# Spare matmuls in TensorE's waits, an earlier weight setup and new engine orders in a fused four-layer graph network

## What was changed

A letter F is added to PE's strings: at each one PE runs two matmuls of 128 x 512 whose results nobody reads. There are 42 of them in the HEAD and 31 in the TAIL, none in the loop. The attention vectors of the first layer are loaded once (one partition, 8 KB) instead of being broadcast by DMA to 128 partitions; PE spreads them into PSUM with four matmuls against a row of ones. The head weights come in four DMAs, and the dot products are taken head by head, ahead of the masks. All fifteen strings are new; those of PE and DVE are shown, and POOL's and ACT's loop strings.

```diff
 HEAD = {
-    "pe": "AAAAAAAAAAAAXAABABBBBABBBBAAXBABXAAAAAAAASBAACBBBCBABBCCAXBCACBBACBAAAACCAAACCAAC",
-    "dve": "SSAASXASAASAAAXAASAAAAABBSBABBAABBABSAASAABBAAABBABBBAAABAACBBBBBAABABACACBCCXAACBCCBAAABABABCAAABCCCACXBB",
+    "pe": "SFFFFFFFFFAFAFFFFFFFFFFFFFFFFAAFFFAFFAAAAAAAAFABBABBAFFFBBBFAAFBBBAFXAAAAAAABAAFBBBBAABCACCCBCCBAAFXABBCBACABACACCXAAAAFCXFA",
+    "dve": "SSSAAASAASAAASAAAAAAABAABABBBABBSAAAAAAAABASABABABBBBABBCBBBABXASBACBCCAABCCCACBAXABBBABBACXAXBAABAABCCCAC",
...
 ORDER = {
-    "pe": "BABBDBCADBCDXCDBCBCACABCDBBDABDAACACACCAADAADCA",
-    "dve": "DCBABADBBDXBADDDBBDCCCCAACCBCAABBBDDABABDADABDACAABADCCCDCDBDA",
-    "act": "XBADBBCABDCBAACCBDABAADCABBADADCDAABCCCDAACAAAAAACBD",
-    "pool": "XACBBABBDCDAAAACA",
+    "pe": "BABBDCBADBCDCDBCBCACABDBCBDABDAACCAACCAADAAADCX",
+    "dve": "CDBBAABDBDBDADDBDBCCCCAAXCBACCABBDBDABABDADABDACABAADCDCCDBCDA",
+    "act": "BADCBBABDBCAACCBDABAADACBBADACADDABCCDAACCAAAAAABCXD",
+    "pool": "ABBCABBDXCDAAAAAC",
...
 TAIL = {
-    "pe": "BBBBADBCADBDBDCCACACDBCBBDADBAACACACAADCCAACDBBBDCBDBCDDCBCBCCDBBBCDCCDABCCCDDCDCCDCDDCCCDDCCDCCDCDDDDDDDDDD",
+    "pe": "BABBDCBACBCDDDBCBACADCBDABBACAABAADACCAACCDBCDFBBCDBCBDCDCBDCCBFDCDFBBBDFFFCCBCDCDFCFFFFCFFFDCCCDCCDDDDFCCCDFCCFFCDDFFDFDADDFFFFFDDFDFFFFDD",
...
+            def spare(tail, times):
+
+                if tail:
+                    RA.acquire(pe, groups, 0)
+                else:
+                    pe.wait_ge(pool_set, 10)
+                bank = RA.bank(0) if tail else RD.bank(0)
+                for n in range(times):
+                    if n:
+                        yield
+                    for k in range(2):
+                        te.matmul(bank.rearrange("p (a n) -> p a n", a=4), ident[:, :],
+                                  bc(ident[:, :].rearrange("p (a n) -> p a n", a=1), [P, 4, P]), start=True, stop=True)
...
             def setup():   # SP
-                sp.dma_start(raw_wh, io["w_heads"].rearrange("h (c p) n -> p h c n", p=P)).then_inc(raw_heads, 16)
-                yield
-                sp.dma_start(raw_a, io["a_heads"].rearrange("(a h) (k n) -> a h k n", a=1, k=2).broadcast_to([P, H0, 2, D])).then_inc(raw_att, 16)
+                sp.dma_start(row_a, io["a_heads"].rearrange("(a h) n -> a h n", a=1)).then_inc(raw_att, 16)
+                w_h = io["w_heads"].rearrange("h (c p) n -> p h c n", p=P)
+                for h in range(H0):
+                    sp.dma_start(raw_wh[:, h:h + 1], w_h[:, h:h + 1]).then_inc(raw_heads[h], 16)
+                    if h == 1:
+                        yield
...
             def setup():   # DVE, now ahead of the masks
+                ve.memset(ones[:, :], 1.0).then_inc(ones_set, 1)
+                dve.wait_ge(att_spread, H0)
+                for h in range(H0):
+                    dve.wait_ge(raw_heads[h], 16)
+                    dot_products(att_dots, [(raw_wh[:, h, c, :], raw_a[:, h, k, :], wa[:, c, k * H0 + h:k * H0 + h + 1])
+                                            for c in range(C) for k in range(2)], junk, 4 * h)
+                yield
...
             def setup():   # PE
+                pe.wait_ge(ones_set, 1)
+                pe.wait_ge(raw_att, 16)
+                for h in range(H0):
+                    te.matmul(psum[:, 2 + h, :], ones[0:1, :], row_a[:, h, :], start=True, stop=True).then_inc(att_spread, 1)
                 yield from ()
```

More of the change, by code:

```diff
@@ L37 @@
 HEAD = {
-    "pe": "AAAAAAAAAAAAXAABABBBBABBBBAAXBABXAAAAAAAASBAACBBBCBABBCCAXBCACBBACBAAAACCAAACCAAC",
-    "dve": "SSAASXASAASAAAXAASAAAAABBSBABBAABBABSAASAABBAAABBABBBAAABAACBBBBBAABABACACBCCXAACBCCBAAABABABCAAABCCCACXBB",
-    "act": "ASAAXASAAXAASAAAAAAAAAASAASBABBBSBXABAABAAABBAAAAAABAAAABAAACABBBBCBAAAXBCBCAAAABBAAACAAABCCCAACCAAAACB",
-    "pool": "SAAAXXAAAAABBBAXBAAAACBAABABBCAAAXACA",
-    "sp": "SSABXXSSXXSXXABXCAX",
+    "pe": "SFFFFFFFFFAFAFFFFFFFFFFFFFFFFAAFFFAFFAAAAAAAAFABBABBAFFFBBBFAAFBBBAFXAAAAAABAAFBBBBAABCACCCBCCBAAFXABBCBACABACACCXAAAAFCXFA",
@@ L43 @@
+    "dve": "SSSAAASAASAAASAAAAAAABAABABBBABBSAAAAAAAABASABABABBBBABBCBBBABXASBACBCCAABCCCACBAXABBBABBACXAXBAABAABCCCAC",
+    "act": "ASAAAASAASASAAXAAAAAAAAXAASAXBBBABBABAABAAAAABAABAAAAAAABBABBAXBCBABCSCCAABAAAABCAAABBCCACBACCAAABAAACA",
+    "pool": "SAAAAAXAAABBABXBAAAABAAABCBCBAAAAAXCX",
+    "sp": "SSXSXSXSXXABXBAXCAX",
 }
 ORDER = {
-    "pe": "BABBDBCADBCDXCDBCBCACABCDBBDABDAACACACCAADAADCA",
-    "dve": "DCBABADBBDXBADDDBBDCCCCAACCBCAABBBDDABABDADABDACAABADCCCDCDBDA",
-    "act": "XBADBBCABDCBAACCBDABAADCABBADADCDAABCCCDAACAAAAAACBD",
@@ L49 @@
-    "pool": "XACBBABBDCDAAAACA",
-    "sp": "BACXXD",
+    "pe": "BABBDCBADBCDCDBCBCACABDBCBDABDAACCAACCAADAAADCX",
+    "dve": "CDBBAABDBDBDADDBDBCCCCAAXCBACCABBDBDABABDADABDACABAADCDCCDBCDA",
+    "act": "BADCBBABDBCAACCBDABAADACBBADACADDABCCDAACCAAAAAABCXD",
+    "pool": "ABBCABBDXCDAAAAAC",
+    "sp": "BAXCDX",
 }
 TAIL = {
-    "pe": "BBBBADBCADBDBDCCACACDBCBBDADBAACACACAADCCAACDBBBDCBDBCDDCBCBCCDBBBCDCCDABCCCDDCDCCDCDDCCCDDCCDCCDCDDDDDDDDDD",
-    "dve": "DBBBBABADCADDDDBBDABCCCCACACACBBDBABDAADDBABADCABAACDCCDBCDDDCDBBBDBDABDDBDBCCCCCCCBDDBBDBCBBDBBCDCBCDCCDDDDDDDDDCDCCCCCCDDDDCDCCDCDCDDDDDDDDDDDDDDDDDD",
@@ L56 @@
-    "act": "BBBADBBACDAACBCACDBADABBCDDAAADACABCADCCAAACAAABCBDDCBBDBCBCCBDDBCBCABDDCDCCDCBBCCDDCCDCDDCDDCCCCDDCCDDDDDDDDDD",
-    "pool": "BABACBBDDCAAAABCCBBCDBCDCDACDCDD",
-    "sp": "ABCBDCCDDD",
+    "pe": "BABBDCBACBCDDDBCBACADCBDABBACAABAADACCAACCDBCDFBBCDBCBDCDCBDCCBFDCDFBBBDFFFCCBCDCDFCFFFFCFFFDCCCDCCDDDDFCCCDFCCFFCDDFFDFDADDFFFFFDDFDFFFFDD",
+    "dve": "DCABBABDDBABDDBDBDCAACCCABACCACABBABADADABBDDCADBABCDCDCBDCDCDBBBDBDBDDDCDCBBCCCCCBDDDDBBBDCBBBDCBCBCDDCCDDDCCDDDCDCDCCACDCDDDCDCDCDCDDDDDDDDDDDDDDDDDD",
@@ L59 @@
+    "act": "DBACBBABCDBAACCBADDAABDDAACAABBAABADAACCCDCACABACDBCDBBBBDCCCDBDBDCDBBCADDCCCCBBCCDCDCCDDCCDDDCCDCCDCDDDDDDDDDD",
+    "pool": "ABACBDBBCAAADABBACCBDCBDCCCDDCDD",
+    "sp": "CBDBCCDDAD",
 }
@@ L80, in series, with pipeline @@
         yield from stage
-def pipeline(eng, key, groups, setup, x, a, b, c, d):
+def pipeline(eng, key, groups, setup, x, a, b, c, d, spare=None):
     end = groups - 1
+    fill = [{"F": spare(n, order[key].count("F"))} if spare else {} for n, order in enumerate((HEAD, TAIL))]
     take(HEAD[key], S=setup(), X=series(x(0, True), x(1), x(2), x(3)), A=series(a(0, True), a(1), a(2)),
-         B=series(b(0, True), b(1)), C=c(0, True))
+         B=series(b(0, True), b(1)), C=c(0, True), **fill[0])
     with eng.Fori(4, groups) as g:
@@ L90, in pipeline @@
     take(TAIL[key], A=a(end), B=series(b(end - 1), b(end)), C=series(c(end - 2), c(end - 1), c(end)),
-         D=series(d(end - 3), d(end - 2), d(end - 1), d(end)))
+         D=series(d(end - 3), d(end - 2), d(end - 1), d(end)), **fill[1])
 class Banks:
@@ L289, in build_program @@
         eps = sb("eps", [P, 1], F32)
+        ones = sb("ones", [1, P], F32)
         xt1 = sb("xt1", [P, 2, C, G], F32R)
@@ L306, in build_program @@
         raw_wp = work[:, late:late + 2048].rearrange("p (k c n) -> p k c n", k=4, c=C)
-        raw_a = work[:, late + 2048:late + 4096].rearrange("p (h k n) -> p h k n", h=H0, k=2)
+        row_a = work[0:1, late + 2048:late + 4096].rearrange("p (h n) -> p h n", h=H0)
         raw_wf = work[:, late + 2048:late + 3072].rearrange("p (k c n) -> p k c n", k=2, c=C)
@@ L316, in build_program @@
         psum = ctx.enter_context(nc.psum_tensor("psum", [P, 8, 512], F32))
+        raw_a = psum[:, 2:2 + H0, :].rearrange("p h (k n) -> p h k n", k=2)
         def ring(name, i, uses):
@@ L322, in build_program @@
         RA, RB, RC, RD = ring("a", 0, 11), ring("b", 2, 8), ring("c", 4, 11), ring("d", 6, 9)
-        raw_heads, raw_att, raw_out, raw_att2 = sem("raw_heads"), sem("raw_att"), sem("raw_out"), sem("raw_att2")
+        raw_heads, raw_att = [sem(f"raw_heads_{h}") for h in range(H0)], sem("raw_att")
+        ones_set, att_spread = sem("ones_set"), sem("att_spread")
+        raw_out, raw_att2 = sem("raw_out"), sem("raw_att2")
         raw_ffn, raw_proj, raw_msg, raw_last = sem("raw_ffn"), sem("raw_proj"), sem("raw_msg"), sem("raw_last")
@@ L593, in setup @@
             def setup():
-                act.wait_ge(raw_heads, 16)
+                for loaded in raw_heads:
+                    act.wait_ge(loaded, 16)
                 sc_.activation(wh[0][:, :, :, :], raw_wh, ACT.Copy).then_inc(heads_rounded, 1)
@@ L797, in _, with dot_products @@
             ch_s.start(0)
-            def dot_products(sem, pairs, slots):
+            def dot_products(sem, pairs, slots, done=0):
                 for n, (w, a, out) in enumerate(pairs):
@@ L803, in dot_products @@
                     if n % len(slots) == len(slots) - 1:
-                        dve.wait_ge(sem, n + 1)
+                        dve.wait_ge(sem, done + n + 1)
             def setup():
+                ve.memset(ones[:, :], 1.0).then_inc(ones_set, 1)
[5 more added lines that the diff above has]
+                yield
                 dve.wait_ge(pool_set, 10)
```

(2 more changed lines are left out.)

## The program it belongs to

```python
def reference(x, adj, ...):
    # L0: graph attention with 4 heads, elu, a second attention over the joined heads, elu, FFN, layer norm
    # L1: masked self-attention with 8 heads, and its projections
    # L2: out = deg * (x @ Wi.T + b) + adj @ (x @ Wj.T)
    # L3: graph attention with one head: concatenate(softmax(e) @ h, h)
    x = _layernorm(x + _L0_gnn_ref(x, adj, L0_gnn_W_heads, L0_gnn_a_heads, ...), axis=-1)
    x = _layernorm(x + _L1_gnn_ref(x, adj, L1_gnn_Wq, L1_gnn_bq, ...), axis=-1)
    x = _layernorm(x + _L2_gnn_ref(x, adj, L2_gnn_W, L2_gnn_b), axis=-1)
    x = _layernorm(x + _L3_gnn_ref(x, adj, L3_gnn_W, L3_gnn_a), axis=-1)
    return x

def _gat_heads(x, adj, W, a):      # the attention of L0; W: [H,F,O], a: [H,2O]
    O = W.shape[-1]
    Wh = jnp.einsum('bnf,hfo->bhno', x, W)
    f1 = jnp.einsum('bhno,ho->bhn', Wh, a[:, :O])
    f2 = jnp.einsum('bhno,ho->bhn', Wh, a[:, O:])
    e = f1[:, :, :, None] + f2[:, :, None, :]
    e = jnp.where(e > 0, e, LEAKY_ALPHA * e)
    e = jnp.where(adj[None, None] > 0, e, NEG_INF)
    attn = jax.nn.softmax(e, axis=-1)
    return jnp.einsum('bhnm,bhmo->bhno', attn, Wh)
```

## Baseline

| | before |
|---|---|
| median of 3 runs | 1375.7 us (1373.8 to 1378.69) |
| the profiled execution | 1374.87 us, span 1373.1 us |
| PE busy | 1243.5 us, 91% |
| DVE busy | 1113.6 us, 81% |
| ACT busy | 884.6 us, 64% |
| POOL busy | 559.4 us, 41% |
| chain that ended last | PE 72%, issue 11%, POOL 6%, DVE 5%, ACT 4% |
| 140 to 1240 us | PE busy 1064.32 of 1100 us, granted clock 1.00 |

### Its profile

The page is one execution under the profiler, slowest core; times in us unless marked ns, Lnnn a source line. Parts: engine busy times, 40 slices in busy tenths (PEclk is TensorE's granted clock), DMA queues, the critical chain, the costliest instruction groups (busy, mean ns, idle before and its releaser), DMA issues.

```text
span 1373.1 us, 39083 instructions
## 1 busy us (share of the span) xinstructions
PE 1243.5 (91%) x13632; PEld 1160.1 (84%) x13632; DVE 1113.6 (81%) x2780; ACT 884.6 (64%) x2695; POOL 559.4 (41%) x507
## 2 busy tenths in 40 slices
PE   1677999999999999999999999999999999999874
PEld 1566999998988999999889999989889999998863
DVE  4556788888888888889888888898888888897653
ACT  2435667666777676766776767667776766667431
POOL 3223444444444434444344444444444344443310
PEclk9979999999999999999999999999999999999965
DMA  6110111111111101010111110111111011100000
GB/s 197 54 32 20 37 36 33 32 40 35 34 42 42 42 27 42 31 42 27 42 42 42 31 38 31 42 31 38 42 42 42 27 36 36 42 27 21 21 13 15
DMA packets 58859, 53.01 MB, mean 39 GB/s; under 512 B 4592, under 2 KB 58416, under 8 KB 58704
## 3 DMA queue, kind: packets, MB, share of 16 engines
q1 hardware_dynamic: 58336, 51.92, 12.8%
q0 software_dynamic: 496, 0.73, 0.3%
HBM read 40.05 MB, written 8.39 MB: 35 GB/s over the span
## 4 chain that ended last, share of the span: by engine, by line
PE 72%; issue 11%; POOL 6%; DVE 5%; ACT 4%; DMA 1%; POOLq 0%; ACTq 0%; SPq 0%; DVEq 0%
PE psum L1128 18%; PE psum L1129 16%; PE psum L1130 16%; POOL hid_lo L553 3%; POOL att_lo L550 3%; PE psum L1285 2%; PE psum L1244 2%; PE psum L1364 2%; PE psum L1348 2%; PE psum L1155 2%; PE psum L1166 2%; PE psum L1335 1%; PE psum L1175 1%; ACT att_hi L708 1%; PE psum L1143 1%
## 5 line engine op out<-in xcount | busy, mean ns | idle before, releaser
L533 POOL TENSOR_TENSOR heads_lo<-work,heads_hi 128x512 fp32r<-128x512 f32 x128 | 168.1, 1324 | 199.4 <-ACT heads_hi L677 199.4
L886 DVE TENSOR_SCALAR work<-work 128x256 f32<-128x256 f32 x256 | 165.7, 697 | 7.8 <-ACT work L685 5.3
L1128 PE MATMUL psum<-share,w_heads_hi 128*128 128x256 f32 x512 | 158.3, 309 | 5.0 <-DVE work L946 2.8
L1128 PE MATMUL psum<-w_out_hi,heads_hi 128*128 128x258 f32 x512 | 150.9, 295 | 0.2 <-POOL heads_lo L533 0.2
L1129 PE MATMUL psum<-w_out_lo,heads_hi 128*128 128x258 f32 x512 | 145.5, 284 | 0.0
L1130 PE MATMUL psum<-share,w_heads_lo 128*128 128x256 f32 x512 | 145.4, 284 | 0.0
L1130 PE MATMUL psum<-w_out_hi,heads_lo 128*128 128x258 f32 x512 | 145.3, 284 | 0.0
L1129 PE MATMUL psum<-share,w_heads_hi 128*128 128x256 f32 x512 | 145.3, 284 | 0.0
L668 ACT ACTIVATE work<-psum 128x512 f32<-128x512 f32 x128 | 76.2, 596 | 77.0 <-PE psum L1130 76.8
L872 DVE BATCH_NORM_STATS2 work<-work 128x6 f32<-128x256 f32 x320 | 119.2, 414 | 4.7 <-POOL work L583 1.5
L683 ACT ACTIVATE work<-work,eps 128x2 f32<-128x2 f32 x160 | 46.4, 290 | 93.5 <-DVE work L877 93.5
(11 more groups left out here) (206 smaller groups left out, 4534.2 us busy)
## 6 DMA issues: line engine op xcount, KB each, us to landing
work<-x_dram SPq DMA_DIRECT2D x64, 256.0 KB, 2.7
work<-xT_dram SPq DMA_DIRECT2D x32, 256.0 KB, 2.6
x_swapped<-x_dram SPq DMA_DIRECT2D x64, 128.0 KB, 2.9
out_dram<-work SPq DMA_DIRECT2D x32, 256.0 KB, 2.2
qkv<-qkv SPq DMA_DIRECT2D x64, 64.0 KB, 2.0
work<-w_heads_dram SPq DMA_DIRECT2D x1, 1024.0 KB, 5.7
work<-a_heads_dram SPq DMA_DIRECT2D x1, 1024.0 KB, 8.5
qkv<-w_out_dram SPq DMA_DIRECT2D x1, 1024.0 KB, 14.9
```

Of the source, the lines that this page charges most:

```text
L533: po.tensor_tensor(ht[1][:, C * h:C * h + C, :], hf[h % 2], ht[0][:, C * h:C * h + C, :].bitcast(F32), ALU.subtract).then_inc(ht_lo, 1)
L886: add[t](ve.tensor_scalar(dst[:, t, :], src[:, t, :], mv[:, t, 0:1], rs[:, t, 0:1], ALU.subtract, ALU.mult))
L1128: te.matmul(out, lhs[0], rhs[0], start=start, stop=False)
```

## Expected

The prediction took PE to set the pace in the loop, with the gain to come from the two ends. Its terms, 3 + 9 + 4 + 3 = 19 us, taken from 1375.7 us gave about 1357 us, range 1343 to 1371.

## Timing with the edit

The kernel now needs 3.3% more time.

The changed kernel takes 1422.15 us (1420.9 to 1423.36, 4 runs) against 1375.06 us, a ratio of 1.033 (95% interval 1.031 to 1.035): 47 us slower, where 1357 us had been forecast. The ends did gain; the loop lost more.

What follows compares the result with a forecast made beforehand.

Steps and rivals of the forecast that it cites:

- The loop: 28 rounds of the loop: no matmul removed, new orders win at most part of one PE wait a round; 3 us gain.
- the one wait of 0.9 us: Loop: PE's wait once a round for the low half of the hidden layer, 25.7 us in all.
- the strongest way to end slower: Loop: new order lengthens each round's wait by 0.9 us, 25 us in all, about 1382 us; chance of slower 0.05.
- The start: Before the first real matmul: small load replaces the 1 MB broadcast, sixteen dot products begin about 3 us earlier; 3 us gain.
- The clock: Both ends: spare matmuls fill PE's waits and should keep the clock up; 9 us gain for both together.
- 14.6 us of possible gain: 60 to 80 us, next stretch, 1320 to 1360 us: half of PE's slow busy time would go at 2.4 GHz.
- The new orders of the ends: First and last rounds, where each engine's queue holds work that others wait for: new orders gain 4 us.

## Looking back

### Why the prediction was wrong

**The main cause.** The kernel became 47 us slower because the new loop orders let POOL start its subtraction of the heads' low half 0.2 us earlier, and so before the second of two DVE TENSOR_SCALARs on 128x128 tiles where it had come 0.02 us behind it. DVE's operation then stood until POOL's was through: 1.52 us for the pair in place of 0.48, and by the shift 1.40 us in place of 0.43 for a third one. PE waited 0.95 us for the low half of the attention output and 0.42 us for the scaled tiles in each round, and a round grew from 38.96 to 41.17 us, 28 times. The two waits are 1.4 us of these 2.2; in the kernel with the delayed DVE operation, PE likewise fell behind by more than it was seen to wait (1.97 against 1.25 us a round). With one semaphore wait that keeps POOL behind DVE's pair, and every new order left in place, the kernel took 1368.6 us and not 1422.2. With the old orders and two tiny writes of DVE before the pair, which moved its second operation 0.02 us back and so just behind POOL's start, the old kernel went from 1376 to 1433 us. One wait more takes 53.5 of the loop's 59 us away, and a short delay makes the loss.

**Why DVE stood.** The Trainium skill says the same in "SBUF — State Buffer", section "Who interferes with whom": of DVE in a mode that uses both of its ports, and GpSimd, "Whoever issues first gets the shared pair for the whole instruction; the other fully blocks", and it names `tensor_scalar` among the operations that can enter such a mode. The trace agrees: where POOL came first, DVE's operation in these meetings ended 0.1 to 0.3 us after POOL's. Where POOL came second, 0.02 us behind a DVE operation of 0.28 us, it took 1.42 in place of 1.29 us: it lost 0.13 us, less than what was left of DVE's by its record, so this side of the rule shows only in part. The trace agrees on `tensor_reduce` too, which the section says never contends on this chip: a reduction of 128x512 took 0.69 us within an operation of POOL, and 0.69 us in the first round of the old kernel, where POOL stood idle.

**The loop: forecast 3 us won, measured 59 us lost.** This is the step that failed. I had written that, as no matmul was removed or added there, new orders could win at most part of the one wait of 0.9 us. That bounds the gain and says nothing of the loss. In the old trace the margin could be read: the second of DVE's pair began at 679.05 us and POOL at 679.07 us. Four of DVE's TENSOR_SCALARs on 128x256 tiles already took 4.05 us together beside POOL: three in each round took 1.1 to 1.4 us where the others took 0.41. The trace shows no wait of PE for what they wrote, and the new orders even brought them down to one a round. So a meeting by itself need not cost time; what counted here was whether PE soon needed what DVE wrote in it or after it. I did not look for which operations were slow beside which engine. I did name a longer wait in each round as the strongest way to end slower, with 25 us for the loop and 1382 us in all (that sum took off the ends as 19 us, which holds the loop's own 3; with 16 it gives 1385); it came with 59 us, as one meeting brought a second and two new waits, and I gave slower a chance of only 0.05.

**The start: forecast 3 us.** The sixteen dot products of DVE began at 9.79 in place of 12.15 us, 2.4 us earlier where I had 3; they now waited for PE's spreading matmuls, which took 7.2 us. The first attention matmul came at 15.9 in place of 18.2 us, 2.3 us. The size was a little off. How much of it is due to the broadcast that is gone is not shown: in the old trace the dot products followed right behind DVE's mask work, which the change also moved behind them.

**The clock: forecast 9 us for the spare matmuls, measured 9.6 us.** With the old loop orders, the kernel took 1362.9 us with the spare matmuls and 1372.5 us without. From 1340 to 1360 us the granted clock was 0.93 with them and 0.65 without. 0.65 is a mix of the two levels of 1.2 and 2.4 GHz; PE was busy 10.7 of these 20 us without them. In the stretch before, from 1320 to 1340 us, it was no higher with them (0.80 against 0.83). The mechanism held, but the cut from 14.6 us of possible gain to 9 rested on no row, so that the number came so near is in part luck.

**The new orders of the ends: forecast 4 us.** Mis-sized. All ends together gave 13.2 us (1376.1 to 1362.9) where 16 were counted; less 9.6 for the spare matmuls, 3.4 to 3.6 us remain for the earlier start and the new orders, where I had 7. The traces split them, though they were not run apart: without the spare matmuls and with the old loop, the changed kernel was 5.3 us ahead of the old one at an attention matmul early in the loop (212.5 against 217.8 us), so some 3 us beside the start's 2.3, and from the last attention matmul of the loop on it took 3.4 us longer than the old one (184.9 against 181.5 us). So the new orders gained in the first rounds about what they lost in the last ones.

**What stays open.** That PE's loop string moves POOL forward is shown: with the old one put back alone, both slow operations were back at 286 and 416 ns. PE's new string alone in the old kernel was not run. With the old string of PE and the new ones of the others the kernel still took 1401.9 us, since PE then transposed for the last layers and the masked attention (stages D and C) 1.9 us apart while DVE's string took C first, and PE waited 0.99 us a round. The new strings with the meetings prevented still give a round of 39.21 against 38.96 us; where these 0.25 us lie was not tried.

### What to carry to other kernels

When DVE and POOL share a loop, list the DVE operations whose time is bimodal or far above the same shape elsewhere, and see whether POOL was running: those are meetings, and an order change on a third engine can make or remove them. Then ask which of them another engine soon waits for, since it is those that cost time here, and how far apart the two starts are: here 0.02 us decided about 2 us a round. Where POOL has slack, one wait that puts it behind the DVE operation can be cheap: here the round with it was at most 0.25 us longer than the old one. Bound a reordering from both sides: the waits in the trace bound what it can win, not what it can lose. Keep a change of the ends and a change of the loop apart when timing; here 13 us of gain hid under 59 us of loss.

### What the runs showed of the hardware

Moving DVE's second operation by 0.02 us, from just ahead of POOL's start to just behind it, cost 1.97 us in each round: the blocked TENSOR_SCALAR waits for all that is left of a POOL operation of 1.3 us, and by that delay a second one meets POOL too. The profile shows this time as busy time of DVE and not as a wait: of a pair of 128x128 TENSOR_SCALARs the free one took 0.28 us and the blocked one 1.32, which the view by lines gives as a mean of about 800 ns in place of 280. So no view of waits names POOL; only a mean far from that of the same shape gives it away. POOL pays too, but less: its operation took 1.42 us where it began 0.01 to 0.02 us behind the start of one of DVE's pair, and about 1.29 us otherwise, also in the delayed kernel, where it began 0.19 us behind the first of the pair.
